# The order of two projection units, L1 and four transposes within a slot on TensorE

### Which function is being tuned?

```python
z_l = einsum('bnd,ed->bne', h, W_lang); z_g = einsum('bnd,ed->bne', h, W_grav); v = einsum('bnd,ed->bne', h, W_V)
zn  = z_l / maximum(norm(z_l), EPS)
A_l = maximum(zn @ zn.T, 0) * not_eye
d2  = maximum(sq + sq.T - 2 * z_g @ z_g.T, 0)
A_g = exp(-d2 / (2 * sigma**2)) * not_eye
K   = w_l * row_stochastic(A_l * adj) + (1 - w_l) * row_stochastic(A_g * adj)
x   = layernorm(x + (K @ v) @ W_O.T)
x   = layernorm(x + adj_support_sum(x) + bias)     # einsum('bnf,nm->bmf', x, adj * adj)
```

### What was edited?

On TensorE the longer unit of each slot becomes unit 0, and unit 1 moves behind the transposes: longer unit, L1, four transposes, shorter unit, values. On ACT the high part of unit 1 moves behind the exponential. DVE's and GpSimd's programs are unchanged, but for the units that 0 and 1 stand for.

```diff
-        UNITS = [((0, 1), (0, 2)), ((1, 1), (1, 2)), ((0, 0), (0, 3)), ((1, 0), (1, 3))]
+        UNITS = [((0, 2), (0, 1)), ((1, 2), (1, 1)), ((0, 3), (0, 0)), ((1, 3), (1, 0))]
...
                     mm.then_inc(l1_mm, 1)
-                if m < B - GROUP:
-
-                    pe.wait_ge(ht_lo, n[unit(m + C, 1)[2]])
-                    pe.wait_ge(hu_lo[1], n[m + 4])
-                    project(m + C, 1, hu_ps[1])
                 if m < B:
...
                     pe.wait_ge(k_set, n[m])
                     pe.transpose(s_ps[(m - 1) % 2][:, 0:P], kmat[:, :], ident[:, :]).then_inc(kt_mm, 1)
+                if m < B - GROUP:
+
+                    pe.wait_ge(ht_lo, n[unit(m + C, 1)[2]])
+                    pe.wait_ge(hu_lo[1], n[m + 4])
+                    project(m + C, 1, hu_ps[1])
                 if m + 1 < B:
...
                     act.activation(kt[:, 0, (m - 1) % 2, :], s_ps[(m - 1) % 2][:, 0:P], ACT.Copy).then_inc(kt_hi, 1)
-                if m < B - GROUP:
-                    act.wait_ge(hu_mm[1], n[m + 5])
-                    act.activation(hu_out(0, m + C, 1), by_graph(hu_ps[1][:, :]), ACT.Copy).then_inc(hu_hi[1], 1)
                 split_next(1)
...
                                    bias=exp_bias[:, m % 2:m % 2 + 1]).then_inc(gauss_exp, 1)
+                if m < B - GROUP:
+                    act.wait_ge(hu_mm[1], n[m + 5])
+                    act.activation(hu_out(0, m + C, 1), by_graph(hu_ps[1][:, :]), ACT.Copy).then_inc(hu_hi[1], 1)
                 split_next(2)
```

### Where does the old version spend its time?

How to read it: one execution, slowest core, us unless ns; L and a number is a source line. 1 busy time by engine, 2 the same in 40 slices (tenths; PEclk the granted TensorE clock), 3 DMA queues, 4 the chain that set the end, 5 groups by cost and what they waited for, 6 DMA issues and landing times.

```text
span 1302.4 us, 22602 instructions
## 1 busy us (share of the span) xinstructions
PE 1250.2 (96%) x6422; PEld 1052.3 (81%) x6422; DVE 1137.8 (87%) x3244; ACT 631.4 (48%) x1318; POOL 716.2 (55%) x1547
## 2 busy tenths in 40 slices
PE   9999999999999999999999999999999999999994
PEld 8888888888888888888888888888888888888872
DVE  5489889899889899888998988998988988988986
ACT  5445454454454455444545454544454544554442
POOL 3255556555556555546555546556555556555553
PEclk9999999999999999999999999999999999999996
DMA  8102222212222211222211222211222211221101
GB/s 300 33 17 89 90 89 97 89 45 75 89 96 89 89 56 65 89 97 89 89 64 57 89 97 89 89 68 52 89 97 89 89 75 46 89 97 58 65 28 46
DMA packets 42696, 105.48 MB, mean 81 GB/s; under 512 B 3504, under 2 KB 3632, under 8 KB 38576
## 3 DMA queue, kind: packets, MB, share of 16 engines
q1 hardware_dynamic: 42672, 105.20, 22.6%
HBM read 71.63 MB, written 33.55 MB: 81 GB/s over the span
## 4 chain that ended last, share of the span: by engine, by line
PE 87%; DVE 9%; issue 4%; POOL 0%; ACT 0%; POOLq 0%; DVEq 0%
PE hu_ps L317 33%; PE v_ps L327 21%; PE s_ps L365 14%; PE l_ps L381 7%; PE kv_ps L355 5%; DVE x1f L633 3%; DVE hu L519 1%; PE s_ps L396 1%; PE s_ps L394 1%; PE s_ps L392 1%; PE s_ps L401 1%; DVE edges L626 1%; DVE scores L617 1%; PE s_ps L306 1%; PE kv_ps L306 1%
## 5 line engine op out<-in xcount | busy, mean ns | idle before, releaser
L317 PE MATMUL hu_ps<-ht,u_w 128*128 128x512 f32 x1902 | 474.5, 391 | 0.0
L317 PEld LDWEIGHTS hu_ps<-ht,u_w 128*128 128x128 f32 x1902 | 349.3, 188 | 66.0
L327 PE MATMUL v_ps<-vo_w,ht 128*128 128x512 f32 x1536 | 384.2, 399 | 0.0
L327 PEld LDWEIGHTS v_ps<-vo_w,ht 128*128 128x128 f32 x1536 | 279.0, 188 | 54.4
L365 PEld LDWEIGHTS s_ps<-hu,ht 128*128 128x128 f32 x1536 | 198.7, 191 | 49.2 <-issue 41.6
L365 PE MATMUL s_ps<-hu,ht 128*128 128x256 f32 x1536 | 206.3, 284 | 29.8 <-DVE hu L519 29.8
L474 ACT ACTIVATE p_sb<-s_ps 128x256 f32<-128x256 f32 x128 | 49.2, 385 | 330.9 <-PE s_ps L365 330.9
L678 POOL TENSOR_TENSOR ht<-xt,ht 128x512 fp32r<-128x512 f32 x128 | 171.5, 1352 | 5.0 <-ACT ht L434 5.0
L519 DVE TENSOR_TENSOR hu<-hu_ps,hu 128x512 fp32r<-128x512 f32 x254 | 170.3, 671 | 3.7 <-ACT hu L460 3.4
L718 POOL TENSOR_SCALAR var_eps<-moments 128x2 f32<-128x2 f32 (+1 forms) x129 | 29.9, 232 | 253.2 <-DVE moments L612 253.2
L652 DVE TENSOR_TENSOR res<-kv_ps,xn 128x512 f32<-128x512 f32 x128 | 88.1, 688 | 74.7 <-PE kv_ps L355 74.6
(11 more groups left out here) (115 smaller groups left out, 1978.7 us busy)
## 6 DMA issues: line engine op xcount, KB each, us to landing
xt<-xt_dram SPq DMA_DIRECT2D x32, 1024.0 KB, 6.4
xn<-x_dram SPq DMA_DIRECT2D x32, 1024.0 KB, 5.4
out_dram<-y SPq DMA_DIRECT2D x128, 256.0 KB, 2.0
xt<-w_lang_dram SPq DMA_DIRECT2D x4, 256.0 KB, 4.2
xt<-w_grav_dram SPq DMA_DIRECT2D x1, 1024.0 KB, 7.7
xn<-w_v_dram SPq DMA_DIRECT2D x1, 1024.0 KB, 10.0
xn<-w_ot_dram SPq DMA_DIRECT2D x1, 1024.0 KB, 12.1
bias<-bias_dram SPq DMA_DIRECT2D x1, 256.0 KB, 9.5
```

Source lines behind the costliest of these rows:

```text
L317: mm = pe.matmul(ps[:, :], u_w[:, a, kind, row_at[d] + c - d, :], ht[:, b, (m // C) % 2, d, :, :], start=(d == 0 and (a, b) == PASSES[0]), ...
L327: mm = pe.matmul(v_ps[:, :], ht[:, a, (m // GROUP) % 2, c, m % GROUP, :], vo_w[:, b, c, :], start=(c == 0 and (a, b) == PASSES[0]), stop=( ...
```

### How long did it take before?

| | |
|---|---|
| time, median of 3 runs | 1304.51 us (1303.02 to 1304.65) |
| span of the profiled execution | 1302.4 us |
| TensorE matmuls busy | 1250.2 us, 96% |
| DVE busy | 1137.8 us, 87% |
| ACT busy | 631.4 us, 48% |
| GpSimd (POOL) busy | 716.2 us, 55% |
| granted TensorE clock, 100 to 1200 us | 1.00 |

### What did the forecast say?

The prediction took TensorE to bound the loop, so that only its waits move the end: 56 us for p_down, 19 us at group heads and some 6 us more, about 80 us. It forecast 1385 us, range 1345 to 1405.

### Faster or slower?

The kernel now needs 7.9% more time.

The changed kernel took 1408.24 us (median of 4 runs, 1404.9 to 1409.17) against 1304.02 us: a ratio of 1.0794, 95% interval 1.0778 to 1.0809. It is 104 us slower, 3 us above the predicted range.

The account below looks back on a forecast made before the run.

Parts of the forecast that it names:

- TensorE bounds the loop, and the end moves only by TensorE's waits: Loop on TensorE: the change takes no arithmetic away, so only TensorE's waits move the end; about 80 us in sum.
- The transposes wait for `p_down`: TensorE's transposes: ACT runs p_down behind unit 0's high part, costing 0.45 us of wait in each of 124 slots, 56 us.
- L1's later place makes DVE's tail late: Group head: L1 follows the longer unit, so TensorE's wait grows from 0.99 to about 1.6 us, 31 times, 19 us.
- DVE's lateness costs some 6 us more in the slots with a 6-matmul unit 1: Slots with a 6-matmul unit 1: DVE's lateness should cost some 6 us on top of the group-head wait.
- The sum of about 80 us: Whole loop: 56 us for p_down, 19 us at the heads and some 6 us more; 1385 us predicted.
- The other side: the group wait disappears: Group head: earlier transposes, p_down ready, DVE's earlier tail removes the 0.99 us wait 31 times, 1274 us; faster by over 0.2%: 0.06.

### Why was the prediction right about the direction and too low?

The main cause is the longer unit in front. With nothing but the order of the units changed, the kernel before went from 1304.62 to 1368.82 us (one run), 64 us of the 104. DVE works in program order, and ahead of its instruction `scores` it takes two things that come behind that unit: the sum with L1's result, and the low part of unit 0. Either makes its tail late, that is, the rest of its slot up to the low part of unit 1, which TensorE's scores of the next group wait for. In the changed kernel it was L1: in the slot into a group's head DVE began L1's sum 1.52 us later than before, and its tail ended 1.50 us later.

The transposes' lost cover is the second cause. Moving `p_down`, the result on ACT that the second transpose reads, ahead of unit 0's high part took the changed kernel from 1408.24 to 1367.34 us (one run). On top of that, L1 moved early within the longer unit gave 1366.67 us, and DVE's low part of unit 0 moved behind `near` gave 1365.01 us (one run), each about 2 us or less; both moves together gave 1318.2 us, 49 us. That the two together undo the late tail is shown. How they do it is only in part the removal of waits: in the group's last slot DVE then waited 1.20 us for ACT's `kt`, and the tail was shorter in `x1f` and the `edges` behind it, which now lay mostly behind GpSimd's splits (0.98 us and not 2.85). The 14 us left (1318.2 against 1304.2 us) belong to the slots around a group's head; they were read from the trace and not tested.

**TensorE bounds the loop, and the end moves only by TensorE's waits: this step failed for some 18 of the 104 us.** The waits account for 84 us, which alone would have given about 1388 us, inside the range of 1345 to 1405. The rest was lost while TensorE worked, at a lower clock. Behind 12 of 30 group heads the granted clock fell to 0.50, and the slot took 11.4 to 11.5 us instead of 9.9 to 10.0. The prediction put the clock at nothing. With the same stop filled with eight spare matmuls the clock stayed up and the kernel took 1392.47 us, 15.8 us less. Before the change the stop was 1 us, and the slots behind it all took 9.5 us.

**The transposes wait for `p_down`, 0.45 us a slot, 124 times, 56 us: right in kind, counted too often.** The slots that do not run into a group's head went from 9.41 to 9.81 us, so the wait costs 0.40 us there. That is three slots in four, 93 in all, and 37 us. In the fourth DVE ends the slot, and TensorE's wait for `p_down` only shortens its wait at the head.

**L1's later place makes DVE's tail late, so the wait at the head grows from 0.99 to 1.6 us, 19 us: right in kind, too small in size.** The wait became 2.11 us, and the slot into the head grew by 1.50 us, 46 us in 31 groups. Counted from the end of L1, the tail took 7.1 us and not 6.8, among it 0.20 us in which `x1f` waited for GpSimd's `rstd`, and TensorE was ready after 4.95 us and not 5.2. L1 was also not the only thing late: moving it early, with `p_down` already first, gained 0.7 us, since DVE then waited for the high part of unit 0 (79.8 us in the list of waits) where it had waited for L1. The code showed that instruction ahead of `scores`; the prediction followed only one of the two.

**DVE's lateness costs some 6 us more in the slots with a 6-matmul unit 1: hardly there.** Of these slots the ones right behind a head took about 0.1 us or less beyond the 0.40 us where the clock did not fall, and the others nothing.

**The sum of about 80 us: near the 84 us of waits by luck.** The term for `p_down` was 19 us too high and that for the head 27 us too low, and the two errors nearly cancel.

The Trainium skill, page "TensorE: Matmul & The Clock Gate", section "What's actually happening", says that TensorE's clock stands at 1.2 GHz when idle and that activity releases it to 2.4 GHz. This trace agrees on the two levels: 0.50 and 1.00 granted, and a nine-matmul unit of 3.72 against 2.23 us. A stop of 2.1 us brought the lower one at 12 of 30 heads and not at the others.

**The other side: the group wait disappears, 1274 us.** It did not happen. `p_down` was not in time (0.18 us of wait in the second transpose's matmul row in every slot), and DVE's tail came later. With `p_down`, L1 and DVE's low part of unit 0 all moved, the wait at the head was 1.2 us, not less than the 0.99 us of before.

That unit 1's place behind the transposes, or ACT's later high part of unit 1, costs anything by itself was not tried. The changed kernel with `p_down` first has both and took 1367.34 us, the kernel before with the units swapped alone has neither and took 1368.82 us (one run each).

### What carries over to other kernels?

When an instruction of the bounding engine is moved, list for every other engine what stands in its program ahead of the next thing that the bounding engine needs, and note which of these come behind the moved work: undoing one of several such waits can show nothing, and the next one in program order may take its place. Ask of every wait that grows on TensorE whether the clock will stay up across it, since a stop of 2 us can cost 1.5 us more after it is over. Give a short result that another engine waits for (here `p_down`) its place ahead of a copy that waits for a longer job.

### What did the runs show of the hardware?

- The granted clock fell after some stops of TensorE of the same length and not after others. Of 30 group heads (second group to last but one) it fell behind 12 with stops of 2.1 us (the changed kernel), behind 8, 10 and 13 with stops of 2.5 us (`p_down` first; L1 early as well; the units swapped alone), behind 17 with stops of 2.0 us (`p_down` first and DVE's low part moved), and behind none with stops of 1.2 us (all three moves) or of 1.0 us (before). Between 2.0 and 2.5 us the length of the stop did not order how often it fell; why, the runs leave open.
- The fall did not come at one point of the stop. In the changed kernel it came 1.0 to 1.6 us after TensorE had taken up work again at 11 of the 12 heads (in the stretches above 1.00 during the stop, 0.50 from 345 to 347 us); with `p_down` first it came 0.1 to 0.5 us before the stop ended.
- A fall cost 1.5 us in the slot behind it in the changed kernel (11.45 against 9.94 us on average), and 1.2 to 1.4 us in the other runs.
- In the changed kernel DVE's `x1f` took 1.51 us in a group's last slot, beside GpSimd's splits, and 0.55 us in the slot before, where GpSimd had none. Timeline of DVE and GpSimd:

```profile
752.53 0.55 DVE L633 TENSOR_SCALAR x1f<-res,moments,rstd 128x512 f32<-128x512 f32 x1 [0.20 <-POOL rstd L720]
...
762.34 1.51 DVE L633 TENSOR_SCALAR x1f<-res,moments,rstd 128x512 f32<-128x512 f32 x1 [0.20 <-POOL rstd L720]
...
762.27 2.70 POOL L678 TENSOR_TENSOR ht<-xt,ht 128x512 fp32r<-128x512 f32 x2
```

The Trainium skill, page "SBUF — State Buffer", section "SBUF: two separate sides", says that DVE and GpSimd share a port pair that one of them holds for a whole instruction; these rows agree with that, though no run here took the splits away. The longer row stands in the very slot that the next group waits for; before the change it took 1.42 us there.
